# A graph attention kernel: the super with masked tiles moved ahead, and the last super worked on in two halves

## The edit

The super with masked tiles becomes the third of the last sixteen (SHORT, number 194), and the supers behind it read their edges 492 lower (OVERLAP), so that the last super is a full one. Its eight tiles are gathered in the order of the two halves, with a semaphore of its own for the second half. VectorE, ScalarE and TensorE work on it half by half, and the first half's window is added and stored while the second is worked on. The last sixteen supers are written out on VectorE, without the copies that stage the indices of supers beyond the last. The row-by-row fetches of the last sixteen supers start one super later, behind a new load of their row numbers.

```diff
-TAIL = E - SUPER
-OVERLAP = (NSUPER - 1) * SUPER - TAIL
+OVERLAP = NSUPER * SUPER - E
 NGROUP = NSUPER * HALVES
 REPEATED = OVERLAP - (G - 1) * P
-LAST_TILES = [(G - 1) * HALVES] + list(range(1, G * HALVES, HALVES))
-FULL = NGROUP - HALVES
+SHORT_TILES = [(G - 1) * HALVES] + list(range(1, G * HALVES, HALVES))
 GP = 104
...
+SHORT = NSUPER - UNROLL + 2
+FULL = HALVES * SHORT
+SHORT_EDGE = SHORT * SUPER - OVERLAP
...
-        def load_last_attr(eng, s):
-            eng.dma_start(attr[s][:, 0, :, :], edge_attr[TAIL:E - GROUP, :].rearrange("(g p) f -> p g f", p=P)).then_inc(attr_loaded[s], 16)
+        def load_short_attr(eng, s):
+            eng.dma_start(attr[s][:, 0, :, :], edge_attr[SHORT_EDGE:SHORT_EDGE + GROUP, :].rearrange("(g p) f -> p g f", p=P)).then_inc(attr_loaded[s], 16)
             eng.dma_start(attr[s][:, 1, :, :].rearrange("p g f -> p (g f)"),
-                          edge_attr[E - GROUP:E, :].rearrange("(p g) f -> p (g f)", g=G)).then_inc(attr_loaded[s], 16)
+                          edge_attr[SHORT_EDGE + GROUP:SHORT_EDGE + SUPER, :].rearrange("(p g) f -> p (g f)", g=G)).then_inc(attr_loaded[s], 16)
...
+                        if sup == NSUPER - 1 and half == 1:
+                            sp.wait_ge(win_added, NSUPER + 1)
...
+            def gather_second_half(k):
+                for t in range(1, TILES, HALVES):
+                    pool.indirect_dma_start(kv[k][:, t, :], None, kv_table,
+                                            bass.IndirectOffsetOnAxis(idx_slot[k][:, t:t + 1], 0)).then_inc(half_gathered, 16)
...
-                    gather(NSUPER - UNROLL + k, k, True, looped_tiles(k))
-                gather(NSUPER - 1, UNROLL - 1, True, LAST_TILES)
+                    sup = NSUPER - UNROLL + k
+                    gather(sup, k, True, SHORT_TILES if sup == SHORT else looped_tiles(k))
+                gather(NSUPER - 1, UNROLL - 1, True, range(0, TILES, HALVES))
+                gather_second_half(UNROLL - 1)
...
+                act.wait_ge(row_idx_loaded, 16 * (NITER - 1))
+                load_row_idx(act, (NSUPER - UNROLL + ROW_SLOT) * SUPER - OVERLAP)
                 for k in range(UNROLL):
                     sup = NSUPER - UNROLL + k
-                    turned(sup, k, True, k < UNROLL - 2, k == UNROLL - 3)
-                    nodes = row_numbers(act, mybir.EngineType.Activation, NITER - 1, k) if k < ROW_TURNS else []
-                    fetch_rows(act, k, nodes, ROW_PARTS[0])
+                    turned(sup, k, True, OVERLAP if sup + 2 < NSUPER else None, sup + 2 == SHORT)
+                    t = k - 1
+                    nodes = row_numbers(act, mybir.EngineType.Activation, NITER - 1, t, NITER) if 0 <= t < ROW_TURNS else []
+                    fetch_rows(act, t, nodes, ROW_PARTS[0])
                     weights(sup - 1, False)
-                    fetch_rows(act, k, nodes, ROW_PARTS[1])
+                    fetch_rows(act, t, nodes, ROW_PARTS[1])
                     carry_on(sup - 1)
-                    fetch_rows(act, k, nodes, ROW_PARTS[2])
-                weights(NSUPER - 1, False)
-                carry_on(NSUPER - 1)
+                    fetch_rows(act, t, nodes, ROW_PARTS[2])
+                for half in range(HALVES):
+                    act.wait_ge(clip_done, NSUPER + half)
+                    act.wait_ge(msg_done, NSUPER - 1 + half)
+                    nc.scalar.activation(weight[:, half::HALVES, :], clipped[:, half::HALVES, :], ACT.Exp).then_inc(weight_done, 1)
+                    if half == 0:
+                        act.wait_ge(win_summed, HALVES * (NSUPER - 1) + 1)
+                        nc.scalar.copy(carry[0:WINDOW, :], win_ps[0:WINDOW, :]).then_inc(carried, 1)
...
-                if not missing:
+                if ahead:
...
+            def half_messages(half):
+
+                k, s, n = UNROLL - 1, (NSUPER - 1) % 2, NSUPER + half
+                tiles_of = (slice(None), slice(half, None, HALVES))
+                if half == 0:
+                    dve.wait_ge(kv_gathered[k], 16 * (TILES * (NITER - 1) + G))
+                else:
+                    dve.wait_ge(half_gathered, 16 * G)
+                dve.wait_ge(e_done, NSUPER)
+                nc.vector.tensor_tensor(prod[tiles_of], kv[k][:, half::HALVES, 0:F], e_ps[s].rearrange("p (t f) -> p t f", f=F)[tiles_of],
+                                        ALU.mult).then_inc(ke_done, 1)
+                dve.wait_ge(qe_done, NSUPER)
+                dve.wait_ge(ke_done, n)
+                nc.vector.scalar_tensor_tensor(
+                    out=prod[tiles_of], in0=prod[tiles_of], scalar=INV_SQRT_D,
+                    in1=qe_ps[s].rearrange("p (t f) -> p t f", f=F)[tiles_of], op0=ALU.mult, op1=ALU.mult).then_inc(keq_done, 1)
+                dve.wait_ge(keq_done, n)
+                nc.vector.tensor_reduce(logits[tiles_of], prod[tiles_of].rearrange("p t (h d) -> p t h d", d=D), AX.X, ALU.add).then_inc(logits_done, 1)
+                dve.wait_ge(logits_done, n)
+                nc.vector.tensor_scalar(clipped[tiles_of], logits[tiles_of], CLIP, -CLIP, ALU.min, ALU.max).then_inc(clip_done, 1)
+                dve.wait_ge(weight_done, n)
+                nc.vector.tensor_tensor(
+                    msg[s][:, :, half, :].rearrange("p g (a d) -> p g a d", d=D),
+                    kv[k][:, half::HALVES, F:].rearrange("p t (a d) -> p t a d", d=D),
+                    weight[tiles_of][:, :, :, None].to_broadcast([P, G, H, D]), ALU.mult).then_inc(msg_done, 1)
+
+            def add_half(half):
+
+                s, rows = (NSUPER - 1) % 2, slice(half * WINDOW, (half + 1) * WINDOW)
+                dve.wait_ge(win_summed, HALVES * (NSUPER - 1) + half + 1)
+                dve.wait_ge(carried, HALVES * (NSUPER - 1) + 1)
+                dve.wait_ge(x_win_loaded[s], 32 * (NSUPER // 2))
+                dve.wait_ge(win_stored[1], 16 * (NSUPER - 2))
+                nc.vector.tensor_tensor(out_win[s][rows, :], win_ps[rows, :], x_win[s][rows, :], ALU.add).then_inc(win_added, 1)
...
-                with dve.Fori(1, NITER) as i:
+                with dve.Fori(1, NITER - 1) as i:
...
+                for k in range(UNROLL):
+                    i, sup = NITER - 1, NSUPER - UNROLL + k
+                    build_onehot(sup, k % HOT, True)
+                    add_x(sup - 2, k % 2, UNROLL // 2 * i + k // 2, True)
+                    build_shift(sup - 1, False)
+                    before = (k - 1) % UNROLL
+                    rounds = i if k == 0 or before < EARLY else i + 1
+                    messages(sup - 1, rounds, before, TILES - len(SHORT_TILES) if sup - 1 == SHORT else 0, i, k == 0)
                 add_x(NSUPER - 2, NSUPER % 2, NSUPER // 2, True)
                 build_shift(NSUPER - 1, False)
-                messages(NSUPER - 1, NITER, UNROLL - 1, TILES - len(LAST_TILES))
-                add_x(NSUPER - 1, (NSUPER - 1) % 2, NSUPER // 2, True)
+                for half in range(HALVES):
+                    half_messages(half)
+                    add_half(half)
...
+                if by_half:
+                    pe.wait_ge(msg_done, sup + 2)
...
-                    expand(NITER - 1, k, False, int(k == UNROLL - 1))
+                    expand(NITER - 1, k, False, int(k >= SHORT % UNROLL and k % 2 == SHORT % 2))
                     sum_messages(NSUPER - UNROLL + k - 1, (k - 1) % UNROLL, False)
-                sum_messages(NSUPER - 1, UNROLL - 1, False)
+                sum_messages(NSUPER - 1, UNROLL - 1, False, by_half=True)
```

More of the change, by code:

```diff
@@ L228, in build @@
         gather_begun, kv_gathered = sem("gather_begun"), sems("kv_gathered", UNROLL)
+        half_gathered = sem("half_gathered")
         row_idx_loaded, rows_fetched, fetch_begun = sem("row_idx_loaded"), sem("rows_fetched"), sem("fetch_begun")
@@ L250, in load_rows @@
             with nc.allow_non_contiguous_dma("the repeated edges by column"):
-                eng.dma_start(rows[FULL - lead:GP - 1, GQ - 1, :].rearrange("r (p g) -> r p g", g=G),
-                              arr[TAIL:E - GROUP].rearrange("(o g p) -> o p g", o=1, g=G)).then_inc(loaded, 16)
-            eng.dma_start(rows[GP - 1:GP, GQ - 1, :], arr[E - GROUP:E].rearrange("(r e) -> r e", e=GROUP)).then_inc(loaded, 16)
+                eng.dma_start(rows[FULL - lead:FULL + 1 - lead, GQ - 1, :].rearrange("r (p g) -> r p g", g=G),
+                              arr[SHORT_EDGE:SHORT_EDGE + GROUP].rearrange("(o g p) -> o p g", o=1, g=G)).then_inc(loaded, 16)
+            eng.dma_start(rows[FULL + 1 - lead:GP, GQ - 1, :], arr[SHORT_EDGE + GROUP:E].rearrange("(r e) -> r e", e=GROUP)).then_inc(loaded, 16)
         def any_outside(eng):
@@ L292, in load_attr, with load_row_idx, row_numbers @@
                           ).then_inc(attr_loaded[s], 16)
-        def load_last_attr(eng, s):
-            eng.dma_start(attr[s][:, 0, :, :], edge_attr[TAIL:E - GROUP, :].rearrange("(g p) f -> p g f", p=P)).then_inc(attr_loaded[s], 16)
+        def load_short_attr(eng, s):
```

(59 more changed lines are left out.)

## The program it belongs to

```python
h = jnp.maximum(_layernorm(x, axis=-1), 0.0)
Qh = (h @ WQ + bQ).reshape(n, H, D)
Kh = (h @ WK + bK).reshape(n, H, D)
Vh = (h @ WV + bV).reshape(n, H, D)
Eh = (edge_attr @ WE + bE).reshape(-1, H, D)
score = Kh[src] * Qh[dst] * inv_sqrt_d * Eh
score = jnp.exp(jnp.clip(score.sum(-1, keepdims=True), -5.0, 5.0))
wV = jax.ops.segment_sum(Vh[src] * score, dst, num_segments=n)
x = x + wV.reshape(n, H * D)
```

## The kernel as it stood

| | |
|---|---|
| time, median of 3 runs | 2078.12 us (2078.01 to 2078.51) |
| time of the profiled execution | 2078.35 us |
| its span in the profile | 2076.5 us |
| GpSimd busy | 1559.1 us (75%), 1660 instructions |
| TensorE matmul busy | 1534.6 us (74%) |
| VectorE busy | 1028.8 us (50%) |
| ScalarE busy | 427.8 us (21%) |
| mean granted TensorE clock | 0.795 of full speed |

### Profiler output for the unedited kernel

The page is one execution under the profiler, slowest core; times in us unless marked ns, Lnnn a source line. Parts: engine busy times, 40 slices in busy tenths (PEclk is TensorE's granted clock), DMA queues, the critical chain, the costliest instruction groups (busy, mean ns, idle before and its releaser), DMA issues.

```text
span 2076.5 us, 40007 instructions
## 1 busy us (share of the span) xinstructions
PE 1534.6 (74%) x9945; PEld 1252.3 (60%) x9945; DVE 1028.8 (50%) x2285; ACT 427.8 (21%) x1154; POOL 1559.1 (75%) x1660
## 2 busy tenths in 40 slices
PE   6987777777777777778677777777766776777776
PEld 4766566656655566666566556566655655556555
DVE  6766644545545445445444444444444444444444
ACT  3332221212222212112121111111111111111111
POOL 7777777777777777777777777777777777777775
PEclk9999987877788878777877777776777777777776
DMA  8624333333333333333333333333333333333332
GB/s 187 148 75 108 104 96 90 101 90 95 95 94 95 91 93 95 93 90 95 94 95 89 88 89 93 89 87 88 94 88 89 88 93 89 88 89 94 89 89 61
DMA packets 246473, 197.23 MB, mean 95 GB/s; under 512 B 151364, under 2 KB 218520, under 8 KB 246234
## 3 DMA queue, kind: packets, MB, share of 16 engines
q0 software_dynamic: 52768, 105.55, 19.8%
q10 hardware_dynamic: 62440, 55.47, 8.9%
q1 hardware_dynamic: 131151, 35.08, 7.6%
HBM read 179.48 MB, written 16.42 MB: 94 GB/s over the span
## 4 chain that ended last, share of the span: by engine, by line
POOL 36%; PE 19%; issue 18%; ACTq 12%; DVE 7%; ACT 3%; DMA 3%; SPq 2%; POOLq 0%; DVEq 0%
POOL acc L462 27%; POOL kv L462 9%; ACTq L321 7%; ACTq L314 3%; PE wide L1117 3%; PE wide L1124 3%; PE bank_pair L1067 3%; DVE msg L891 2%; PE bank_pair L1008 2%; PE bank_pair L1102 2%; DMA out<-out_win 2%; PE wide L1125 1%; PE wide L1119 1%; ACT onehotT L579 1%; ACTq L290 1%
## 5 line engine op out<-in xcount | busy, mean ns | idle before, releaser
L462 POOL DMA_INDIRECT acc<-kv_table,idx_slot x1185 | 1118.4, 944 | 361.2 <-issue 357.6
L462 POOL DMA_INDIRECT kv<-kv_table,idx_slot x384 | 362.3, 943 | 117.1 <-issue 116.5
L1117 PE MATMUL wide<-msg,onehot 128*64 128x64 f32 x1664 | 167.8, 255 | 352.2 <-DVE msg L891 336.2
L1117 PEld LDWEIGHTS wide<-msg,onehot 128*64 128x64 f32 x1664 | 136.8, 163 | 395.2 <-issue 334.5
L1067 PE MATMUL bank_pair<-w_edge,attrT 128*128 128x128 f32 x1664 | 322.9, 354 | 0.0
L1067 PEld LDWEIGHTS bank_pair<-w_edge,attrT 128*128 128x128 f32 x1664 | 274.2, 250 | 65.6 <-issue 65.6
L911 DVE TENSOR_TENSOR out_win<-wide,x_win 128x64 f32<-128x64 f32 x208 | 46.7, 225 | 493.8 <-ACT carry L591 231.8
L1102 PE MATMUL bank_pair<-q_win,onehotT 128*128 128x128 f32 x1664 | 291.0, 334 | 0.0
L1102 PEld LDWEIGHTS bank_pair<-q_win,onehotT 128*128 128x128 f32 x1664 | 275.6, 250 | 0.0
L1064 PE MATMUL bank_pair<-b,ones 3*128 3x512 bf16 x208 | 99.1, 476 | 159.9 <-ACT attrT L571 153.7
L591 ACT COPY carry<-wide 64x64 f32<-64x64 f32 x416 | 85.7, 206 | 623.0 <-PE wide L1119 427.5
(11 more groups left out here) (107 smaller groups left out, 1562.0 us busy)
## 6 DMA issues: line engine op xcount, KB each, us to landing
attr<-in_edge_attr ACTq DMA_DIRECT2D x207, 256.0 KB
acc<-kv_table ACTq DMA_DIRECT2D x1536, 0.5 KB
acc<-kv_table,idx_slot POOLq DMA_INDIRECT x1185
q_win<-q_table SPq DMA_DIRECT2D x416, 16.0 KB
x_win<-in_x SPq DMA_DIRECT2D x416, 16.0 KB
out<-out_win SPq DMA_DIRECT2D x416, 16.0 KB
kv<-kv_table,idx_slot POOLq DMA_INDIRECT x384
kv_table<-kvq_out SPq DMA_DIRECT2D x10, 560.0 KB
```

The costliest lines, as they stand in the source:

```text
L462: pool.indirect_dma_start(kv[k][:, t, :], None, kv_table, bass.IndirectOffsetOnAxis(idx_slot[k][:, t:t + 1], 0)).then_inc(kv_gathered[k], 16)
L1117: last = nc.tensor.matmul(win_ps[lower, :], onehot[k % HOT][:, g, 0, :], msg[k % 2][:, g, 0, :], start=g == 0, stop=first and g == G - 1)
```

## Measured

The kernel needs nearly the same time, 0.19% less.

The changed kernel takes 2074.34 us (median of 16 runs, 2073.12 to 2075.70) against 2078.11 us for the kernel before (16 runs): 3.77 us less, ratio 0.9981, 95% interval 0.9974 to 0.9988. On another chip the same two kernels took 2073.89 us (11 runs) and 2078.45 us (21 runs): 4.56 us less, ratio 0.9978, interval 0.9969 to 0.9987. The profiled execution of the first chip took 2075.46 us, one of the slower ones; its span is 2073.5 us against 2076.5 before.

The account below looks back on a forecast made before the run. Near the end GpSimd's gathers bound the kernel, then a chain over VectorE, TensorE and stores; 2.6 us from an earlier last add plus 2.0 from the store gave 4.6 us, so 2073.5 us, range 2071.8 to 2075.8.

Parts of the forecast that it names:

- The gathers: GpSimd's indirect gathers near the end: number unchanged, one every 1.25 us, last issued at 2061.70 us, landing near 2064.3.
- VectorE free at 2061.2: VectorE done with the super ahead of the last at about 2061.2 us instead of 2065.26: 3.74 and some 0.25 us earlier.
- The halves: Last super's work in halves: 0.29 us saved on each of four operations, ends near 2065.4 and 2069.6, 2.6 us gained.
- The store: After the last add: the first of two serial stores has run by then, saving another 2.0 us.
- The other side: Last sixteen supers written out on VectorE: slow code loading delays gathers some 5 us, about 2082.5 us; slower given 0.06.

## Review

### Why the time fell by 3.8 to 4.6 us

**The main cause.** The change takes the super ahead of the last out of the way, and cuts what then follows the last gathers into halves. Before, the last gather landed near 2064.3 us, but VectorE was busy with the super ahead until 2065.26, then worked on the whole last super until 2072.24, and two stores followed one after the other until 2076.5. After, VectorE was free at 2061.25, did the first half while the last gathers ran, and ended the second half's add at 2069.73: 2.5 us earlier. The first half's store no longer stands behind that add; from the last add to the end it took 4.26 us before, and 3.77 and 2.3 us in two traced executions of the changed kernel, each on a chip of its own. On a chip where the kernel before took 2079.0 us, and the changed kernel without six of its stores 5.1 us less, neither part did it alone: with the masked super moved and the last super whole the kernel gained 1.83 us (interval 0.0 to 3.7), because VectorE then waits for the last gather and the whole super still needs 7.0 us behind it; with the halves but the masked super still last it gained 1.06 us (2.9 faster to 0.8 slower), because the halves need 8.5 us where the whole super needed 7.0, starting no earlier.

**The gathers.** It was forecast that their number and pace stay, with the last issued at 2061.70: it was issued at 2061.91. Right.

**VectorE free at 2061.2.** The forecast took 3.74 us for three gathers and 0.25 us for an index copy off 2065.26. VectorE turned to the last super at 2061.25. The super ahead started its last gather 3.55 us earlier instead of 3.74, and that gather took 2.95 us to land instead of 2.62, but VectorE's first product came 0.03 us after landing instead of 0.44: without the index copy the saving was 0.4 us, not 0.25. These three make 3.6 us of the 4.0. The other 0.4 came from a term that the forecast did not have: TensorE's sums for the super ahead took 1.83 us instead of 2.19, at a granted clock of 1.00, where in the kernel before it fell during them (0.76 on average). So the forecast time was met in part by luck.

**The halves.** A half's operation was forecast at 0.41 us from the times of 512-wide and 64-wide ones, and took 0.41 to 0.43; the way from a half's first product to its matmuls took 2.36 us, against 2.3. The Trainium skill, VectorE: DVE Perf Modes, "The TRN2 errata", gives (N+151)/0.96 ns for an fp32 add of two tensors; its 691 ns at 512 and, as an estimate by it, 424 ns at 256 are within 3% of the 687 and 412 to 421 ns that products of two tensors took in this trace. The forecast ends of the halves, 2065.4 and 2069.6, were 2065.68 and 2069.73.

**The store: the term that was mis-sized.** The forecast let the first half's store run at once behind its add, and counted 2.0 us for it. Only a part of that came in the first trace of the changed kernel, 0.5 us (from the last add to the end 3.77 us instead of 4.26); in the second it came in full (2.3 us). What was left out is the queue: SyncE issues each store when the one ahead of it has landed, and at the end the windows of four supers are in that queue. It starts only behind the load of x for the last super, which waits for the add of the super two ahead of the last. Before, SyncE had issued the rest and waited 3.0 us for the last add, and leaving out six of the stores changed nothing that shows (2079.17 against 2079.0 us). Now a store is wanted 6.6 us ahead of the old last add (2065.68 against 2072.24), and the queue is not through by then: the first half's store was issued 3.0 us behind its add in the first trace and 1.4 in the second, the last one 1.6 and 0.16 us behind its own.

The last add ended at 2069.73 and 2069.78 in these two traces, so the difference lies behind it. In the first the queue began 1.0 us later: the sums for the super two ahead of the last ran at a granted clock of 0.50 and took 3.0 us, against 1.8 us at 1.00 in the second. In the first trace the half's store also took 2.65 us from its issue to the next instead of 1.86, with no gather running, which is 0.8 of the 1.6 us. One packet of the instruction queue was moved at 2069.0, while that store was under way, and in the second trace at 2069.1, when it had landed; whether that is the reason was not tried.

Leaving out the six stores from the changed kernel brought the first half's store to within 0.25 us of its add and the last to 0.16, and changed the median on one chip by 0.42 us (2073.89 to 2073.47), with ranges that overlap. So the queue is shown to hold back the first half's store, and in one of two traces the last one too; it is not shown to account for the 0.8 us between the forecast of 2073.5 us and the 2074.34 us measured on the first chip. The prediction gave its greatest chance, 0.60, to a gain of more than 0.2%, or 4.2 us: 3.77 us on the first chip is below that, 4.56 us on the other above.

**The other side.** Slow code loading on VectorE, now that its last sixteen supers are written out, was named as the way to a slower kernel, at some 5 us, a size for which no row stood. The last gather, issued 0.21 us later than before, leaves no room for it.

### What to carry to other kernels

When the tail of a kernel is shortened, look at what else was done just in time for the old end: SyncE waited 3.0 us for the old last add, but a store wanted 6.6 us ahead of that add found the queue of serial stores not yet done. Look also at what such a queue waits for before it starts, here a load that stands ahead of it in SyncE's program. Halving the last piece of work makes it longer by itself (8.5 instead of 7.0 us here); it paid where the first half could start while the last data still arrived. A gain of some microseconds at the end of a 2 ms kernel needs the same chip for both kernels: the kernel before took 2078.1, 2078.5 and 2079.0 us on three occasions.

### What the runs showed of the hardware

In the first trace of the changed kernel a 16 KB store of a window took 2.5 to 2.7 us from one issue to the next while gathers of 64 KB went on every 1.25 us (issues from 2057.24 to 2064.99), and 1.86 us when none was running (from 2064.99 to 2068.70), but for the one of 2.65 us. Beside gathers the step is not always that long: one took 1.91 us in the kernel before and one 2.07 us in the second trace. The Trainium skill, DMA: Bandwidth & Descriptors, "Anatomy of one DMA", puts the fixed cost of a DMA issued by GpSimd at about 2.0 us, most of it the receipt from the memory written; SyncE's stores are not issued by GpSimd, but the 1.86 us they show here is near that, and most of those beside gathers lie above it.

TensorE's granted clock fell from its high level to its low one within the tail. Two stretches of the changed kernel, the sums of the super ahead of the last and of the last super's first half: from and to, length, busy times of TensorE, its weight loads, VectorE, ScalarE and GpSimd, granted clock, DMA share, GB/s.

```profile
2058.30:2060.20 1.90, 1.81 (x20) 1.47 (x20) 0.00 (x0) 0.21 (x2) 1.59 (x2) 1.00 0.30 78
...
2063.60:2065.20 1.60, 1.52 (x10) 1.22 (x10) 0.00 (x0) 0.03 (x1) 0.00 (x0) 0.50 0.19 44
```

Between them TensorE had nothing to do for 3.4 us. The eight instructions of the first half's sum took 0.68 us at a clock of 1.00 and 1.12 us at 0.50. The level was not the same in each trace for the super ahead of the last: its sums took 1.83 us here, and 2.53 us in the changed kernel's second trace, at a clock of 0.64 on average.
